# First tap's block written by GpSimd, mask applied by VectorE, in a deformable sampling stage

### What does this kernel compute?

```python
k = 0
for ky in range(K):
    for kx in range(K):
        dx = off[..., k, 0]
        dy = off[..., k, 1]
        px = base_x + (kx - K // 2 + dx) * OS
        py = base_y + (ky - K // 2 + dy) * OS
        samp = _bilinear(value, px, py, H, W, b_idx, g_idx)
        out = out + samp * mask[..., k][..., None]
        k += 1
```

### Which lines change?

For the first tap GpSimd no longer writes its block to `part` for VectorE to add: it waits until the volume has been cleared (`zeroed`) and writes the outer product into the volume (`first_ready`). VectorE waits for that and adds the other eight. The mask is applied by VectorE to all nine taps in one instruction, for the step that follows, after its sixth addition. The step's planes still follow one to each addition, now eight, and the rest at the end.

```diff
+    ADDS = TAPS - 1
...
-        TAPS_AHEAD, PARTS_AHEAD, PLANES_AHEAD = TAPS + 2, TAPS + 1, RING
+        TAPS_AHEAD, PARTS_AHEAD, PLANES_AHEAD = ADDS + 2, ADDS + 1, RING
...
-                        hold(pool, hx_ready, k + 1)
-                        hats = hx[:, bass.ds(at, HATS)].rearrange("p (k s x) -> p k s x", k=TAPS, s=WIN)
-                        mask = om[:, bass.ds(c & 1, 1), 2].rearrange("p a (k x) -> p (a k) x", k=TAPS)
-                        for x in range(TAPS):
-                            nc.gpsimd.tensor_tensor(hats[:, x], hats[:, x], mask[:, x].unsqueeze(1).to_broadcast([P, WIN, BLK]),
-                                                    ALU.mult).then_inc(masked, 1)
...
                         hold(pool, hy_ready, k + 1)
-                        hold(pool, masked, k * TAPS + (TAPS + 1))
+                        hold(pool, masked, k + 2)
...
+                        def place(shape):
+                            wy, wx = shape
+                            first = vol[:, bass.ds((word >> 4) + (k & 1) * VOL, wx * BLK)]
+                            dst = bass.AP(first.tensor, first.offset, [first.ap[0], [CELL, wy], [BLK, wx], [1, BLK]])
+                            nc.gpsimd.tensor_tensor(dst, *hats_of(at, wy, wx), ALU.mult).then_inc(first_ready, 1)
+
+                        hold(pool, zeroed, now(pool, z_reg))
+                        split(pool, pool.snap(word & 15), 0, SHAPES, place)
...
-                        with pool.Fori(0, TAPS) as x:
+                        with pool.Fori(1, TAPS) as x:
...
+            def mask_hats(m, c):
+                hold(dve, hx_ready, m + 1)
+                hats = hx[:, bass.ds((m & 1) * HATS, HATS)].rearrange("p (k s x) -> p k s x", k=TAPS, s=WIN)
+                mask = om[:, bass.ds(c & 1, 1), 2].rearrange("p a (k x) -> p (a k) x", k=TAPS)
+                nc.vector.tensor_tensor(hats, hats, mask.unsqueeze(2).to_broadcast([P, TAPS, WIN, BLK]), ALU.mult).then_inc(masked, 1)
...
-                        hold(dve, zeroed, now(dve, z_reg))
-                        with dve.Fori(0, TAPS) as x:
+                        hold(dve, first_ready, now(dve, k_reg))
+                        dve.reg_add(epochs_left, epochs_left, -1)
+                        with dve.Fori(0, ADDS) as x:
                             add()
+                            with dve.If(x == 5):
+                                next_mask()
                             with dve.If(now(dve, left, NTV) > 0):
                                 product()
```

More of the change, by code:

```diff
@@ L944, in stage_c @@
         coef = room.ps("coef", [P, RING * SLOT])
-        (tables_in, cleared, om_in, biased, hat_step, hx_ready, hy_ready, masked, part_ready, tap_done, zeroed, coef_in, rows_ready, patch_in,
+        (tables_in, cleared, om_in, biased, hat_step, hx_ready, hy_ready, masked, first_ready, part_ready, tap_done, zeroed, coef_in, rows_ready, patch_in,
          a_ready, b_ready, a_free, b_free, acc_ready, copied, samp_out, spare) = room.sems(
-            "tables_in cleared om_in biased hat_step hx_ready hy_ready masked part_ready tap_done zeroed coef_in rows_ready patch_in "
+            "tables_in cleared om_in biased hat_step hx_ready hy_ready masked first_ready part_ready tap_done zeroed coef_in rows_ready patch_in "
             "a_ready b_ready a_free b_free acc_ready copied samp_out spare")
@@ L1075, in first_planes @@
                 with act.If(now(act, nt2, NTV) > 0):
-                    act.wait_ge(tap_done, h * TAPS + (TAPS_AHEAD - TAPS))
+                    act.wait_ge(tap_done, h * ADDS + (TAPS_AHEAD - ADDS))
                     for t in range(RING):
@@ L1139, in _ @@
                             with act.If(c < NCH - 1):
-                                hold(act, masked, h * TAPS + 1)
+                                hold(act, masked, h + 1)
                                 act.wait_ge(om_in, c * 16 + 16)
@@ L1144, in _ @@
                         hold(act, biased, c + 1)
-                        hold(act, part_ready, h * TAPS + (PARTS_AHEAD - TAPS))
+                        hold(act, part_ready, h * ADDS + (PARTS_AHEAD - ADDS))
                         at = slot * HATS
@@ L1182, in _ @@
             pool.sem_inc(part_ready, PARTS_AHEAD)
-            pool.sem_inc(masked, 1)
             hold(pool, tables_in, 64)
             k_reg, c_reg, a_reg = counter(pool, "pool_step"), counter(pool, "pool_chunk"), counter(pool, "pool_tap", TAPS_AHEAD - 1)
+            z_reg, z_next = counter(pool, "pool_cleared", 1), counter(pool, "pool_cleared_next", 1)
             tap_at, word_reg = counter(pool, "pool_tap_at"), counter(pool, "pool_word")
@@ L1199, in _ @@
             with pool.Fori(0, BG) as bg:
+                nt = of_group(pool, bg, PAR_NT, MINT, NTV)
                 ny, nx = of_group(pool, bg, PAR_NY, 1, MAXN), of_group(pool, bg, PAR_NX, 1, MAXN)
@@ L1218, in _, with hats_of @@
                         hold(pool, hy_ready, k + 1)
-                        hold(pool, masked, k * TAPS + (TAPS + 1))
+                        hold(pool, masked, k + 2)
                         pool.reg_mov(tap_at, bg * NPAR + PAR_TAP)
-                        with pool.Fori(0, TAPS) as x:
+                        def hats_of(src, wy, wx):
+                            return (hx[:, bass.ds(src, wx * BLK)].rearrange("p (s x) -> p s x", x=BLK).unsqueeze(1).to_broadcast([P, wy, wx, BLK]),
+                                    hy[:, bass.ds(src, wy * BLK)].rearrange("p (s x) -> p s x", x=BLK).unsqueeze(2).to_broadcast([P, wy, wx, BLK]))
+                        word = fetch(pool, word_reg, now(pool, tap_at, BG * NPAR - 1), TAPMAX)
+                        def place(shape):
[5 more added lines that the diff above has]
+                        split(pool, pool.snap(word & 15), 0, SHAPES, place)
+                        pool.reg_mov(z_reg, z_next)
+                        pool.reg_add(z_next, z_next, nt)
+                        pool.reg_add(tap_at, tap_at, 1)
+                        with pool.Fori(1, TAPS) as x:
                             a = now(pool, a_reg)
                             word = fetch(pool, word_reg, now(pool, tap_at, BG * NPAR - 1), TAPMAX)
-                            src = pool.snap(at + x * (WIN * BLK))
+                            src = pool.snap(at + nc.s_assert_within(x, 1, TAPS - 1) * (WIN * BLK))
                             to = pool.snap(((a + 1) & 1) * (WIN * WIN * BLK))
@@ L1228, in make @@
                                 wy, wx = shape
-                                left = hx[:, bass.ds(src, wx * BLK)].rearrange("p (s x) -> p s x", x=BLK).unsqueeze(1).to_broadcast([P, wy, wx, BLK])
-                                down = hy[:, bass.ds(src, wy * BLK)].rearrange("p (s x) -> p s x", x=BLK).unsqueeze(2).to_broadcast([P, wy, wx, BLK])
                                 dst = part[:, bass.ds(to, wy * wx * BLK)].rearrange("p (t s x) -> p t s x", t=wy, s=wx)
                                 pool.wait_ge(tap_done, a)
-                                nc.gpsimd.tensor_tensor(dst, left, down, ALU.mult).then_inc(part_ready, 1)
+                                nc.gpsimd.tensor_tensor(dst, *hats_of(src, wy, wx), ALU.mult).then_inc(part_ready, 1)
                             split(pool, pool.snap(word & 15), 0, SHAPES, make)
@@ L1244, in _ @@
             dve.sem_inc(tap_done, TAPS_AHEAD)
+            dve.sem_inc(masked, 1)
             dve.wait_ge(cleared, 4)
@@ L1247, in _ @@
             a_reg, q_reg = counter(dve, "dve_tap", TAPS_AHEAD), counter(dve, "dve_plane", 1)
-            k_reg, z_reg, z_next = counter(dve, "dve_step"), counter(dve, "cleared_by", 1), counter(dve, "cleared_next", 1)
+            k_reg = counter(dve, "dve_step", 1)
             rows_reg, rows_next, fresh = counter(dve, "row_base"), counter(dve, "rows_next", 1), counter(dve, "dve_fresh")
@@ L1251, in _ @@
             tap_at, tap_word, plane_word = (counter(dve, f"dve_{n}") for n in ("tap_at", "tap_word", "plane_word"))
-            base_reg = counter(dve, "vol_base")
+            base_reg, c_reg, epochs_left = counter(dve, "vol_base"), counter(dve, "dve_chunk"), counter(dve, "epochs_left")
             def add():
@@ L1302, in product, with next_mask @@
                     dve.reg_add(r, r, n)
+            def mask_hats(m, c):
[3 more added lines that the diff above has]
+                nc.vector.tensor_tensor(hats, hats, mask.unsqueeze(2).to_broadcast([P, TAPS, WIN, BLK]), ALU.mult).then_inc(masked, 1)
+            def next_mask():
+                k, c = now(dve, k_reg), now(dve, c_reg, NCH)
+                with dve.If(now(dve, epochs_left) > 0):
+                    mask_hats(k, c)
+                with dve.Else():
+                    dve.reg_add(c_reg, c_reg, 1)
+                    with dve.If(now(dve, c_reg, NCH) < NCH):
+                        mask_hats(k, now(dve, c_reg, NCH))
+                    dve.sem_inc(spare, 1)
+            hold(dve, om_in, 16)
+            mask_hats(0, 0)
             with dve.Fori(0, BG) as bg:
@@ L1308, in _ @@
```

(14 more changed lines are left out.)

### Where does the old version spend its time?

The page is one execution under the profiler, slowest core; times in us unless marked ns, Lnnn a source line. Parts: engine busy times, 40 slices in busy tenths (PEclk is TensorE's granted clock), DMA queues, the critical chain, the costliest instruction groups (busy, mean ns, idle before and its releaser), DMA issues. The chain is left out here.

```text
span 17041.6 us, 326564 instructions
## 1 busy us (share of the span) xinstructions
PE 13040.7 (77%) x74292; PEld 10030.6 (59%) x74293; DVE 12599.2 (74%) x7843; ACT 5775.1 (34%) x8699; POOL 8238.2 (48%) x3659
## 2 busy tenths in 40 slices
PE   5888699999967777777777777776777777777764
PEld 3444377777746555665655666565566566556553
DVE  5555322223349999999999999999899899999983
ACT  1222011111114444444444444444444444444430
POOL 0000000000026776777677677767667776776750
PEclk9888655556659999999999999999999999999997
DMA  3333343434310000100001000001000001100019
GB/s 103 118 118 121 84 99 90 101 90 106 99 60 28 28 29 30 39 28 28 26 26 42 29 27 30 28 30 39 28 27 28 28 28 37 34 28 28 27 31 259
DMA packets 744722, 964.03 MB, mean 57 GB/s; under 512 B 227333, under 2 KB 670981, under 8 KB 735878
## 3 DMA queue, kind: packets, MB, share of 16 engines
q1 hardware_dynamic: 640134, 797.02, 16.9%
q10 hardware_dynamic: 104448, 165.18, 3.1%
HBM read 544.17 MB, written 417.91 MB: 56 GB/s over the span
## 5 line engine op out<-in xcount | busy, mean ns | idle before, releaser
L1233 POOL TENSOR_TENSOR c_part<-c_hx,c_hy x1728 | 5833.5, 3381 | 3319.9 <-DVE c_vol L1268 3297.5
L1347 PE MATMUL c_acc<-c_ident,c_prod_a 128*128 128x128 f32 x26442 | 3638.2, 293 | 2735.6 <-DVE c_prod_a L1287 2725.8
L1347 PEld LDWEIGHTS c_acc<-c_ident,c_prod_a 128*128 128x128 f32 x26442 | 3124.0, 150 | 3507.2 <-DVE c_prod_a L1287 3496.6
L1268 DVE TENSOR_TENSOR c_vol<-c_vol,c_part x1728 | 3702.1, 2142 | 674.9 <-ACT c_vol L1070 313.3
L1287 DVE TENSOR_TENSOR c_prod_a<-c_coef,c_patch 128x1920 f32 (+3 forms) x2052 | 3832.4, 1868 | 369.4 <-PE c_acc L1347 174.5
L1287 DVE TENSOR_TENSOR c_prod_b<-c_coef,c_patch 128x1920 f32 (+3 forms) x2052 | 3445.6, 1679 | 2.9 <-PE c_acc L1347 2.7
L1063 ACT ACTIVATE c_coef<-c_vol x2052 | 1259.5, 614 | 6162.6 <-DVE c_prod_b L1287 5505.7
L1347 PE MATMUL c_acc<-c_ident,c_prod_b 128*128 128x128 f32 x23616 | 3185.8, 287 | 152.5 <-DVE c_prod_b L1287 111.3
L1347 PEld LDWEIGHTS c_acc<-c_ident,c_prod_b 128*128 128x128 f32 x23616 | 2785.8, 149 | 402.7 <-DVE c_prod_b L1287 369.2
L896 PE MATMUL b_ps<-b_wall,b_xn 97*128 97x108 f32 (+3 forms) x7680 | 2902.0, 574 | 57.6 <-DVE b_xn L688 35.3
L896 PEld LDWEIGHTS b_ps<-b_wall,b_xn 97*128 97x128 f32 x7680 | 2249.0, 340 | 710.5 <-issue 478.3
(11 more groups left out here) (185 smaller groups left out, 4728.7 us busy)
## 6 DMA issues: line engine op xcount, KB each, us to landing
c_patch<-v_d SPq DMA_DIRECT2D x432, 424.0 KB, 3.9
om_d<-b_omst SPq DMA_DIRECT2D x144, 864.0 KB, 5.6
c_om<-om_d ACTq DMA_DIRECT2D x192, 648.0 KB, 4.2
b_raw<-x_d SPq DMA_DIRECT2D x128, 768.0 KB, 10.4
v_d<-a_zero SPq DMA_DIRECT2D x36, 2448.0 KB, 20.5
v_d<-a_zero SPq DMA_DIRECT2D x32, 1296.0 KB, 20.9
a_xh<-in_x SPq DMA_DIRECT2D x64, 576.0 KB
x_d<-a_tmp SPq DMA_DIRECT2D x64, 576.0 KB, 7.4
```

The lines of the kernel that those rows point to most:

```text
L1233: nc.gpsimd.tensor_tensor(dst, left, down, ALU.mult).then_inc(part_ready, 1)
L1268: nc.vector.tensor_tensor(dst, dst, src, ALU.add).then_inc(tap_done, 1)
L1347: last = nc.tensor.matmul(acc[:, at + j * P:at + (j + 1) * P], prod[:, s * CCOL + j * P:s * CCOL + (j + 1) * P], ident[:], is_transpose=Tr ...
```

### What were the times without the change?

| | |
|---|---|
| median of 3 runs | 17041.93 us (17032.84 to 17073.83) |
| profiled execution | 17043.4 us, span 17041.6 us |
| VectorE busy, 9000 to 15000 us | 5491.55 of 6000 us |
| GpSimd busy, 9000 to 15000 us | 4259.30 of 6000 us |
| TensorE busy, 9000 to 15000 us | 4456.12 of 6000 us |
| mask on GpSimd, L1212 | 1728 instructions, mean 1245 ns |
| outer product on GpSimd, L1233 | 1728 instructions, mean 3381 ns |
| clearing a plane on ScalarE, L1070 | 2052 instructions, mean 640 ns |
| additions' wait for GpSimd, 9000 to 15000 us | 55.5 us, 19 times |
| additions' wait put down to ScalarE's clearing | 170.1 us, 67 times |

### What did the forecast say?

VectorE's time in each sampling step was taken as the bound: 2.86 + 1.3 + 0.6 - 3.4 - 0.8 = 0.56 us gained a step, times 192 about 108 us, giving 16935 us, range 16790 to 17200.

### What happened to the run time?

Change in run time: +2.8%.

The changed kernel takes 17516.42 us (median of 4 runs, 17499.43 to 17583.06), the kernel before in the same session 17041.65 us. The ratio is 1.028 with a 95% interval of 1.0254 to 1.0306: slower, by about 475 us, or 2.5 us in each of the 192 steps. The profiled execution has a span of 17497.7 us, 456.1 us more than before.

A forecast was written before the change was run, and what follows sets the result against it.

The forecast's parts named there:

- What bounds the stage: Sampling stage, 192 steps of about 60 us: VectorE is almost never idle within a step, so its time counts.
- The first tap's addition, 2.86 us: VectorE, each sampling step: the first tap's addition goes, removing 2.86 us.
- 1.3 us off the second tap by less standing still: VectorE's second-tap addition, 3.64 us: GpSimd ready sooner and a short outer product beside it should take 1.3 us off.
- 0.6 us of waits for GpSimd gone: VectorE's waits for GpSimd, 55.5 us in 99 steps, were to go: 0.6 us a step.
- The new chain of clearing, first block and second block: Step's end: the new wait, some 9 us long, should fit into the last three planes.
- The mask, 3.4 us: VectorE, each step: the mask's 3,024 elements, at the 1,920-element product's rate, add 3.4 us.
- The feared standstill beside GpSimd: Rival: GpSimd's outer product halts VectorE's mask, 3.3 us more a step, about 17570 us; slower in all 0.28.
- 0.8 us for the left-over plane: VectorE, each step: one plane more without an addition before it waits for the engines behind, adding 0.8 us.
- the two additions' terms: VectorE, each step: 2.86 us for the first tap's addition removed and 1.3 us off the second tap's.

### Why was the prediction wrong?

The forecast was 16935 us, a gain of 0.56 us a step from five terms; the kernel took 17516.42 us, a loss of 2.5 us a step. The change bought no VectorE time and added idle time to it. The measured main cause is the idle time before the first of the two pieces in which a plane is multiplied: 369.4 us before and 774.1 us after, 404.7 us more, where the span of the profiled runs grew by 456.1 us. 227 us of it stand in the tap loop, mostly behind VectorE's own register work, and 178 us before the planes that are left over at the step's end.

- **What bounds the stage: right.** VectorE sets the pace. GpSimd's busy time fell from 8238.2 to 6736.2 us of the whole kernel, and nothing came of it.
- **The first tap's addition, 2.86 us: a little high.** It was read from one row. Over all steps this addition took 2.49 us in the mean.
- **1.3 us off the second tap by less standing still: half right.** That tap fell from 3.03 to 1.98 us in the mean, near what was said, but five of the later ones grew by 0.04 to 0.25 us. For one of them, the eighth, the trace shows why: GpSimd, held up by the mask, ran into it. All additions together: 19.28 us a step before, 16.20 after. With 2.49 us for the one that went, 0.59 us is left of the 1.3. Part of even that came back as idle time: the plane behind a shorter addition waited for VectorE's register work.
- **0.6 us of waits for GpSimd gone: wrong as a cause, near as a number.** In the stretch from 9000 to 15000 us the waits that the profile puts down to GpSimd were 55.5 us before and 48.5 us after. The idle time before the step's first addition fell from 3.35 to 2.86 us, but it was hardly a wait for any engine: of 593 us before these additions in 191 steps the sequencer stood at a semaphore for 9.5 us, and for 15.5 of 548 us after. The rest is the register work of the step's start. The label moved from ScalarE's clearing to "issue" while that work stayed. The new chain of clearing, first block and second block fitted into the last planes, as was forecast.
- **The mask, 3.4 us: right.** It took 3.317 us in the mean, with 0.18 us a step of waiting for ScalarE's hats before it, which had no term. The feared standstill beside GpSimd, which would have made the time about 17570 us, came once in 192 steps, where GpSimd had started 1.5 us before the mask: 6.93 us. Otherwise GpSimd started after the mask and stood still itself. That price is close to the measured time, but only by chance: the loss lies elsewhere.
- **0.8 us for the left-over plane: about right.** The waits of these planes rose by 0.92 us a step, and by the sequencer's records 0.82 us of it is waiting for a buffer that TensorE frees. One such plane cost 0.87 us.
- **No term for the register work: the step that failed.** The forecast took the mask as one instruction among others and did not count the branch that asks in every turn of the tap loop whether to make it, nor the way that VectorE's sequencer needs from an addition to the product behind it. The branch lengthened that way by 0.22 us in every turn, and some additions became shorter than the way. Where nothing held the sequencer, the gaps rose from 110 to 432 and from 50 to 248 us, with 2.11 and 2.38 us in the median from the addition's start to the product's. The idle time before planes covered by an addition or the mask rose by 1.18 us a step, that before the later additions by 0.24 us.

Added up in the same terms: -2.49 - 0.59 (additions) - 0.49 (step's start) + 3.32 + 0.18 (mask and its wait) + 0.92 (left-over planes) + 1.18 + 0.24 (gaps in the loop) = +2.27 us a step, times 192 about 436 us of the 456 us. From the forecast's -0.56 us to this are 2.8 us: 1.4 us is the gaps in the loop, 1.1 us the two additions' terms that were put too high.

That the branch lengthened the way is shown by the sequencer's records of all turns. Its share of the gaps, at most 95 us directly, is an estimate; the rest goes with the shorter additions ahead of the planes and with a sequencer that is less often ahead of its engine; this division was not tried. No kernel without the branch was timed, so how much of the loss would go with it stays open.

### What carries over to other kernels?

An instruction moved to the bounding engine must be cheaper there than what it replaces: here 3.3 us came for 2.49 us, and the 1.2 us of GpSimd's work for each tap had cost nothing, since GpSimd waited for VectorE anyway. Where a loop's engine instructions are 1.4 to 2 us long and its register path from one to the next is over 2 us, that path is a resource like any engine: the branch on the loop's counter added 0.22 us to it in every turn, and an instruction that gets shorter than the path gives back idle time. And an operation that covers the pace of a slower engine behind it must, when it is moved, go where the cover is missing, ahead of the left-over planes and not beside an addition that covers already.

### What did the runs show of the hardware that was not expected?

- An instruction of VectorE with both inputs in SBUF and one of GpSimd exclude each other, and the earlier one goes on, as far as the rows here show. VectorE's mask stayed at 3.30 us with GpSimd's outer product started 0.63 us into it, and that took 6.40 us in place of 3.85 us. With GpSimd's outer product 1.53 us ahead, the mask took 6.93 us. Short instructions of GpSimd behave alike: its mask instructions in the kernel before took 0.90 us in the median with no addition of VectorE beside them (1078 times) and 2.31 us with one (650 times), while one of these additions kept 1.94 us. The products, which read their coefficients from PSUM, are not touched: 2.15 us each beside a running outer product and without one.
- A branch of 63 ns in the sequencer's record made the way between two engine instructions 0.22 us longer with the register move that belongs to it, and a load of one word from SBUF to a register took 0.31 us.
- A gap with no engine named can still be a wait. In the kernel before, the sequencer, and not the engine, once stood at a semaphore until TensorE freed a buffer at 10135.80 us; the product started 0.63 us later, and the profile calls its 0.53 us of idle time "issue". And 313.3 us of idle time that the profile puts down to ScalarE's clearing were nearly all the sequencer's own register work at the step's start: of the 593 us of idle time there it stood at a semaphore for 9.5 us.
